# Graph attention and a routed FFN: edge keys ahead of the rest, W@[Wr, a] and bias by matmul, the leaky exponential as a larger of two, logits as columns of the aggregation

### Which function is being tuned?

```python
xt = layernorm(x)                                  # [625, 512]
h = xt @ W + b_w
e = leaky_relu((h @ a[:512])[dst] + (h @ a[512:])[src] + b_a, 0.2)
w = exp(e)
alpha = w / segment_sum(w, dst)[dst]
x = x + segment_sum(alpha[:, None] * h[src], dst)
xt = layernorm(x)
logits = xt @ Wr + br                              # 8 experts
G, idx = max(softmax(logits)), argmax(softmax(logits))
y = relu(xt @ W1[idx] + b1[idx]) @ W2[idx] + b2[idx]   # per row its own expert
out = x + G[:, None] * y
```

### What does the change do?

The edges come in 160 chunks of 125 instead of 157 of 128, each with two one-hot rows of 128 instead of 128 and 120, and one comparison makes the 16 rows of 8 chunks. The edges are loaded first by ScalarE's queue, cast, and transposed before x; keys are made from the transposed indices. x comes as one transfer of the last 13 rows of all blocks and three of 112 rows each. W·a and W·Wr are matmuls with a transposed W; the biases enter the projections by a matmul of a 33-row operand; copies of a and b_w on all partitions are not loaded. The score is the larger of exp(z) and exp(0.2 z), made from a bank that holds the repeated destination scores. h@Wr is 8 more columns of the aggregated matrix, so the logits come out of the aggregation, with a term for x made from xn@Wr, and the second transposes and logit matmuls go. Three experts' weights are loaded early, the fourth after the one-hots' space is free.

```diff
+CH = 125
+NCH = E // CH
+HC = NCH // 2
+WIN = 128
 GN = 100
 NG = -(-N // GN)
 NP = NG * GN
 GW = GN * NB
-WC = WIN * NB
-BAT = 5
-NBAT = -(-NCH // BAT)
-LATE_H = (24, 46)
-EARLY_AGG = (114,) * NB
-BUSY_START = 15
+BAT = 8
+NBAT = NCH // BAT
+RB = 15
+RING = RB * BAT
+OHW = 2 * WIN
+EARLY_FROM = 84
+LATE_HALVES = {8: 6, 24: 7, 40: 8, 56: 9}
+LARGER = {13: 0, 14: 1, 15: 2, 16: 3, 17: 4}
+WEIGH = {18: 0, 19: 1}
+ESLOTS = 4
+SMALL_AFTER = 8
...
+def window(c):
+    return 625 * (c // 32) + 156 * (c // 8 % 4) + 19 * (c % 8) - 52
+ONE, HWR, SDST, SSRC, XWR = D, D + 1, D + 9, D + 10, D + 11
...
+            xv = x.rearrange("(b p) n -> p b n", p=BP)
+            sp.dma_start(rows[XP:BP, :, 0:D], xv[XP:BP, :, :]).then_inc(x_tails, 16)
+            def load_x(i):
+                b0, b1 = GROUPS[i]
+                sp.dma_start(rows[0:XP, b0:b1, 0:D], xv[0:XP, b0:b1, :]).then_inc(x_loaded[i], 16)
+            load_x(0)
             for k in range(2):
                 sp.dma_start(wg[:, 2 * k:2 * k + 2, 0:D],
                              w_gnn[k * 256:(k + 1) * 256, :].rearrange("(k p) n -> p k n", p=128)).then_inc(wg_loaded[k], 16)
-            sp.dma_start(bw_bc[:, :], b_w.partition_broadcast(128)).then_inc(bw_loaded, 16)
-            sp.dma_start(ba_bc[:, :], b_a.partition_broadcast(128)).then_inc(ba_loaded, 16)
-            sp.dma_start(wr_sb[:, :, :], w_r.rearrange("(k p) n -> p k n", p=128)).then_inc(small_loaded, 16)
-            sp.dma_start(br_bc[:, :], b_r.partition_broadcast(BP)).then_inc(small_loaded, 16)
-            sp.dma_start(b1_row[:, :], b1.rearrange("e (k p) -> (e k) p", p=128)).then_inc(small_loaded, 16)
-            sp.wait_ge(fill_made, 1)
-            sp.dma_start(xs_dram.rearrange("(e p) r -> p e r", p=CAP),
-                         fill[:, :].unsqueeze(1).to_broadcast([128, NE, ROW])).then_inc(fill_stored, 16)
...
+            def exp_scores(k):
+                sdst = sdst_bank[0:BP, 0:NB * 128].rearrange("p (b n) -> p b n", b=NB)[:, :, 0:BP]
+                if k >= ESLOTS:
+                    act.wait_ge(wexp_ready, k - ESLOTS + 1)
+                nc.scalar.activation(wexp[:, k, 0:N].rearrange("p (b n) -> p b n", b=NB), sdst, ACT.Exp,
+                                     bias=hx[:, k, SSRC:SSRC + 1])
+                nc.scalar.activation(e_low[:, k % ESLOTS, :].rearrange("p (b n) -> p b n", b=NB), sdst, ACT.Exp,
+                                     bias=s_low[:, k:k + 1], scale=SLOPE).then_inc(exps_made, 1)
...
+            def make_keys():
+                dve.wait_ge(keys_turned, 1)
+                dve.wait_ge(consts_made, BANDS)
+                srcT, dstT = key_bank[0:CH, 0:NCH], key_bank[0:CH, NCH:2 * NCH]
+                link(nc.vector.tensor_scalar(hi_t[:, :], srcT, -(BP - 1) / 2, 1.0 / BP, ALU.add, ALU.mult))
+                link(nc.vector.tensor_scalar(hi_t[:, :], hi_t[:, :], TURN, None, ALU.add))
+                link(nc.vector.tensor_scalar(hi[:, :], hi_t[:, :], TURN, None, ALU.subtract))
+                twice = [CH, NCH, 2]
+                nc.vector.scalar_tensor_tensor(key_d[:, :, 0, :], hi[:, :].unsqueeze(2).to_broadcast(twice), -float(BP),
+                                               srcT.unsqueeze(2).to_broadcast(twice), ALU.mult, ALU.add)
+                link(nc.vector.scalar_tensor_tensor(keyT[:, 1, :], dstT, float(NB), hi[:, :], ALU.mult, ALU.add))
+                link(nc.vector.tensor_tensor(key_d[:, :, 1, :], keyT[:, 1, :].unsqueeze(2).to_broadcast(twice),
+                                             shift[0:CH, :].unsqueeze(2).to_broadcast(twice), ALU.subtract))
...
             def onehots(q):
-                n = min(BAT, NCH - q * BAT)
                 if q >= RB:
                     dve.wait_ge(onehots_free, q - RB + 1)
-                to = ring[:, (q % RB) * BAT:(q % RB) * BAT + n, :]
-                for s, c0, w in ((0, 0, CH), (1, CH, WC)):
-                    shape = [128, n, w // 2, 2]
-                    ins = nc.vector.tensor_tensor(
-                        to[:, :, c0:c0 + w].rearrange("p c (w t) -> p c w t", t=2),
-                        iota_b[:, 0:w].rearrange("p (w t) -> p w t", t=2).unsqueeze(1).to_broadcast(shape),
-                        key_d[:, s, q * BAT:q * BAT + n, :].unsqueeze(2).to_broadcast(shape), ALU.is_equal)
-                ins.then_inc(onehots_made, 1)
+                at = (q % RB) * BAT
+                shape = [CH, 2 * BAT, WIN // 2, 2]
+                nc.vector.tensor_tensor(
+                    ring[0:CH, at:at + BAT, :].rearrange("p c (s w t) -> p (c s) w t", s=2, t=2),
+                    iota_b[0:CH, :].rearrange("p (w t) -> p w t", t=2).unsqueeze(1).to_broadcast(shape),
+                    key_d[:, q * BAT:(q + 1) * BAT, :, :].rearrange("p c s t -> p (c s) t").unsqueeze(2).to_broadcast(shape),
+                    ALU.is_equal).then_inc(onehots_made, 1)
+            def larger(k):
+                dve.wait_ge(exps_made, k + 1)
+                nc.vector.tensor_tensor(wexp[:, k, 0:N], wexp[:, k, 0:N], e_low[:, k % ESLOTS, :],
+                                        ALU.max).then_inc(wexp_ready, 1)
...
+            def base_logits():
+                dve.wait_ge(minus_wr_ready, 1)
+                dve.wait_ge(sd1_ready, 1)
+                dve.wait_ge(h_copied, NB + 1)
+                shape = [BP, NB, NE]
+                nc.vector.tensor_tensor(base_m[:, :, :], mv[:, :, 0:1].to_broadcast(shape),
+                                        minus_wr[:, :].unsqueeze(1).to_broadcast(shape), ALU.mult)
+                link(nc.vector.tensor_tensor(base[:, :, :], hx[:, :, XWR:XWR + NE],
+                                             sd1[:, :].unsqueeze(2).to_broadcast(shape), ALU.mult))
+                link(nc.vector.tensor_tensor(base[:, :, :], base[:, :, :], base_m[:, :, :], ALU.subtract))
...
-                nc.vector.scalar_tensor_tensor(rows[:, b, 0:HH], pa[0:BP, 0:HH], den[:, b % 2, 1:2], rows[:, b, 0:HH],
+                nc.vector.scalar_tensor_tensor(rows[:, b, 0:HA], pa[0:BP, 0:HA], den[:, b % 2, 1:2], rows[:, b, 0:HA],
                                                ALU.mult, ALU.add)
-                nc.vector.scalar_tensor_tensor(rows[:, b, HH:D], pc[0:BP, 0:D - HH], den[:, b % 2, 1:2],
-                                               rows[:, b, HH:D], ALU.mult, ALU.add).then_inc(x2_ready, 1)
+                nc.vector.scalar_tensor_tensor(raw0[:, b, :], pc[0:BP, DEN + 1:HC2], den[:, b % 2, 1:2], base[:, b, :],
+                                               ALU.mult, ALU.add)
+                nc.vector.scalar_tensor_tensor(rows[:, b, HA:D], pc[0:BP, 0:D - HA], den[:, b % 2, 1:2],
+                                               rows[:, b, HA:D], ALU.mult, ALU.add).then_inc(x2_ready, 1)
...
-                dve.wait_ge(logits_done, b + 1)
                 dve.wait_ge(var_ready, NB + b + 1)
                 link(nc.vector.scalar_tensor_tensor(raw[:, b, :], minus_wr[:, :], rows[:, b, MEAN:MEAN + 1],
-                                                    logit_bank[0:BP, b * NE:(b + 1) * NE], ALU.mult, ALU.add))
+                                                    raw0[:, b, :], ALU.mult, ALU.add))
...
+            def weights_of_small():
+                for kb in range(KB):
+                    pe.wait_ge(wgT_ready, kb + 1)
+                    for j in range(KB):
+                        last = nc.tensor.matmul(ext_ps[:, kb * 10:kb * 10 + 10], wgT[:, kb, j, :], w_small[:, j, :],
+                                                start=(j == 0), stop=(j == KB - 1), skip_group_check=True)
+                last.then_inc(ext_done, 1)
...
-                    if i == 0:
-                        pe.wait_ge(wg_loaded[k // 2], 16)
-                    if i == 2 and k == 0:
-                        pe.wait_ge(wa_ready, 3)
-                    last = nc.tensor.matmul(h_bank[i % 3][0:BP, 0:HH], xnT[:, k, b * BP:(b + 1) * BP],
-                                            wg[:, k, t * HH:(t + 1) * HH], start=(k == 0), stop=(k == KB - 1))
-                last.then_inc(h_done, 1)
+                    nc.tensor.matmul(to, xnT[:, k, b * BP:(b + 1) * BP], wg[:, k, at], start=(k == 0), stop=False)
+                pe.wait_ge(bias_ready, t + 1)
+                nc.tensor.matmul(to, pick[:, :], brow_r[:, at], start=False, stop=True).then_inc(h_done, 1)
...
             def repeat_sdst():
                 for k in range(NB):
-                    pe.wait_ge(diag_ready, k + 1)
-                    to = sdst_bank[0:BP, k * BP:(k + 1) * BP] if k < 4 else sdst_last[0:BP, :]
-                    last = nc.tensor.matmul(to, ones_f[0:BP, 0:BP], diag[:, k, :], start=True, stop=True)
+                    pe.wait_ge(h_copied, copies(k, 1))
+                    last = nc.tensor.matmul(sdst_bank[0:BP, k * 128:k * 128 + BP],
+                                            hx[:, k, SDST:SDST + 1].to_broadcast([BP, BP]), ident[0:BP, 0:BP],
+                                            start=True, stop=True, skip_group_check=True)
```

(167 more changed lines are left out.)

500 lines of the change are left out of this document (216 added, 284 removed).

### What does the profiler show before the change?

One profiled execution on the slowest core, in us unless ns is written; L12 is line 12 of the kernel. 1 busy time (PEld: TensorE's weight loads), 2 busy tenths in 40 slices (PEclk: granted clock), 3 DMA queues, 4 the chain that ended last, 5 costly groups with the idle time before them and its releaser, 6 DMA issues.

```text
span 168.0 us, 2644 instructions
## 1 busy us (share of the span) xinstructions
PE 137.4 (82%) x953; PEld 118.9 (71%) x953; DVE 122.3 (73%) x280; ACT 54.0 (32%) x106; POOL 62.0 (37%) x91
## 2 busy tenths in 40 slices
PE   6514199997891869799999997889999999999940
PEld 6503087886781757688888996738989989899730
DVE  0332999999989998658788774116999999985810
ACT  3006254546167000010212012117836527457000
POOL 5202499799708900010532352000041451362031
PEclk9985559999997556999999999999999999999996
DMA  2597699999970000075012102299909999901011
GB/s 61 180 261 174 237 302 246 392 386 388 387 279 13 0 0 0 4 250 250 13 55 62 30 33 71 56 272 331 370 34 271 343 391 318 336 4 59 22 35 46
DMA packets 15235, 29.23 MB, mean 174 GB/s; under 512 B 2474, under 2 KB 2818, under 8 KB 15090
## 3 DMA queue, kind: packets, MB, share of 16 engines
q1 hardware_dynamic: 13116, 26.26, 46.4%
q0 software_dynamic: 1760, 2.58, 4.9%
q10 hardware_dynamic: 342, 0.16, 0.4%
HBM read 24.30 MB, written 5.51 MB: 177 GB/s over the span
## 4 chain that ended last, share of the span: by engine, by line
PE 51%; DVE 27%; DMA 13%; issue 3%; ACT 1%; SPq 1%; POOL 1%; POOLq 0%; DVEq 0%
DVE ring_xs L679 17%; PE pb L1158 15%; DMA rows<-in_x_dram 9%; PE pb L1038 8%; PE pb L1039 7%; PE pb L1179 4%; PE pb L1181 4%; PE pb L1180 4%; DMA xs_dram<-rows,slot_i 3%; PE pb L1084 2%; PE pb L1145 2%; DVE wexp_xsT L658 2%; PE pb L1115 2%; DMA ring_xs<-xs_dram 2%; DVE wt_fill L689 2%
## 5 line engine op out<-in xcount | busy, mean ns | idle before, releaser
L679 DVE TENSOR_TENSOR ring_xs<-iota_b,key_d 128x640 bf16<-128x640 bf16 (+1 forms) x64 | 36.2, 631 | 0.0
L459 POOL DMA_INDIRECT out_dram<-ring_xs x8 | 14.5, 1806 | 45.6 <-DVE ring_xs L869 45.6
L1158 PEld LDWEIGHTS pb<-wexp_xsT,w_sb 128*128 128x128 f32 x256 | 29.5, 192 | 0.4
L1158 PE MATMUL pb<-wexp_xsT,w_sb 128*128 128x128 f32 x256 | 29.7, 275 | 0.0
L959 PE MATMUL pb<-wg,xnT 128*125 128x257 f32 x80 | 19.2, 394 | 0.1
L1038 PE MATMUL pb<-hx,wt_fill 125*125 125x257 f32 x50 | 17.1, 426 | 2.0 <-DVE wt_fill L689 2.0
L863 DVE TENSOR_TENSOR w_lo<-w_sb,w_hi 128x2048 fp32r<-128x2048 f32 x7 | 16.0, 2286 | 3.0 <-ACT w_hi L604 3.0
L1009 PE MATMUL pb<-ring_xs 128*128 128x120 bf16 (+7 forms) x193 | 12.0, 225 | 6.3 <-ACT hx L521 3.6
L959 PEld LDWEIGHTS pb<-wg,xnT 128*125 128x125 f32 x80 | 15.2, 196 | 2.7 <-issue 0.4
L604 ACT CAST w_hi<-w_sb 128x2048 fp32r<-128x2048 f32 x7 | 13.3, 1905 | 11.2 <-PE pb L1181 11.2
L1009 PEld LDWEIGHTS pb<-ring_xs 128*128 128x128 bf16 x193 | 10.8, 108 | 8.0 <-ACT hx L521 3.8
(11 more groups left out here) (134 smaller groups left out, 243.7 us busy)
## 6 DMA issues: line engine op xcount, KB each, us to landing
w_sb<-in_L_ffn_W_dram SPq DMA_DIRECT2D x16, 1024.0 KB, 11.3
xs_dram<-wt_fill SPq DMA_DIRECT2D x1, 2068.0 KB, 11.8
ring_xs<-xs_dram SPq DMA_DIRECT2D x8, 258.5 KB, 4.5
ring_xs<-in_L_ffn_b_dram SPq DMA_DIRECT2D x1, 2048.0 KB, 7.1
rows<-in_x_dram SPq DMA_DIRECT2D x5, 250.0 KB
wg<-in_L_gnn_W_dram SPq DMA_DIRECT2D x2, 512.0 KB, 14.2
a_bc<-in_L_gnn_a_dram SPq DMA_DIRECT2D x1, 512.0 KB, 14.9
bw_bc<-in_L_gnn_b_w_dram SPq DMA_DIRECT2D x1, 256.0 KB, 14.5
```

What stands on the lines that cost most here:

```text
L459: pool.indirect_dma_start(out=out, out_offset=bass.IndirectOffsetOnAxis(ap=xs[:, e, TOK:TOK + 1].bitcast(U32), axis=0), in_=xs[:, e, 0:D], ...
L679: ins = nc.vector.tensor_tensor(to[:, :, c0:c0 + w].rearrange("p c (w t) -> p c w t", t=2), iota_b[:, 0:w].rearrange("p (w t) -> p w t", t ...
L1158: last = nc.tensor.matmul(to, w1_sb[:, e % WBUF, k, f * 128:(f + 1) * 128], xsT[:, e % 2, k, :], start=(k == 0), stop=(k == KB - 1))
```

### How long did it take before?

| | before |
|---|---|
| time, median of 3 | 169.84 us (168.09 to 169.99) |
| profiled execution, span | 168.0 us |
| TensorE busy | 137.4 us (82%) |
| VectorE busy | 122.3 us (73%) |
| ScalarE busy | 54.0 us (32%) |
| GpSimd busy | 62.0 us (37%) |
| mean granted TensorE clock | 0.909 |
| DMA | 29.23 MB, mean 174 GB/s |

### Did it help?

The kernel now needs 2.3% more time.

The kernel after takes 172.74 us (171.86 to 174.02) against 169.92 us before on the same chip: a ratio of 1.0231, 95% interval 1.0176 to 1.0285. On another chip it took 172.15 us against 169.59, ratio 1.0105 (1.0025 to 1.0184). It is slower by 1 to 2%, where 151 us was forecast. The executions of one kernel spread by up to 3.5%: a median is over all of them, a ratio with its interval only over those within about 1.5% of the fastest, and a profile shows a single one.

What follows compares the result with a forecast made beforehand. It took the kernel before to be bound by VectorE up to the first weighted band. It summed 169.84 - 11 (earlier aggregation) - 7 (aggregation and tail) - 1 to about 151 us, range 143 to 160.

Steps and rivals of the forecast that it cites:

- VectorE would need 12 us less for the one-hots and start them earlier: Before the first weighted band: 20 comparisons of about 1.2 us replace 36.2 us, some 12 us less, starting about 14 us earlier.
- The last score near 45 us and the first aggregation near 50 us: Scores through TensorE and ScalarE: last one near 45 us, first aggregation near 50 us instead of 60.79, 11 us gained.
- 7 us in the aggregation: Aggregation: TensorE loses transposes and logit products, VectorE becomes the limit; 1 us a block and 3 us in the tail.
- The tail: End of the aggregation, before the scatter that started at 102.97 us: 3 us saved, part of the 7 us.
- The expert stage stays at 65 us: Expert stage: stays at about 65 us; loading the fourth expert late costs nothing or 1 us.
- The way to be slower that was named: Chain to the scores at half clock throughout, aggregation past 66 us, about 173 us; slower by over 2% given 0.03.

### Why was the prediction wrong?

The change makes the kernel slower because nothing that it saves reaches the end. The aggregation starts at 64.84 us instead of 60.79 (at 62.65 us in a second profile), and from there to the last scatter it takes 42.2 us, as before. Of the 22 us between forecast and measurement, 15 lie ahead of the first aggregation and 7 between it and the scatter.

Two losses of some 9 us each do it, and taking either away alone makes the kernel faster than before. The first is new work on TensorE ahead of the scores: without the transposes of W and the products of W with Wr and a (W@[Wr, a]), which the scores and logits then lack, it took 163.15 us. The second is a stop at chunk 84 of the 160 chunks of counts, where the first destination block is aggregated: with this block behind the counts it took 163.88 us. The kernel before took 168.8 to 169.7 us beside them. From TensorE's first counts to the first residual the kernel after needs 33.1 us, and 24.9 us with the block behind the counts.

- **VectorE would need 12 us less for the one-hots and start them earlier: right, and worth nothing by itself.** 20 comparisons of 1.22 us replaced 36.2 us, and the first ran at 12.1 us. But VectorE then stood still for 17.6 us. It reads two small sums behind batch 8 of the 20, and TensorE makes them at 45 us, behind six half projections. Reading them behind batch 12 alone gave nothing (171.72 us), since ScalarE then was the limit: it copied four late halves of h, which TensorE projects among the counts, between the exponentials, and each copy waited for TensorE. With that order changed too it took 161.74 us, and the stretch from the sums to the first aggregation fell from 19.7 to 15.4 us. This takes the stop at chunk 84 away by another way (25.5 us from the first counts to the first residual), which is why the gains do not add.

- **The last score near 45 us and the first aggregation near 50 us: this step failed.** The last exponential ended at 60.5 us and the first aggregation began at 64.84. The forecast named the new work on TensorE but gave it no price, and it left out the order in which TensorE and ScalarE take it. With nothing changed but the transposes of W and the products W@[Wr, a] left out, counts began at 35.6 us instead of 46.2 (44.0 in the second profile). TensorE waited 4.2 us for 16 KB of Wr that stood last in its queue; behind the wait the clock was at its lower level (0.50 from 17 to 23 us), and the first projection took 3.55 us where others took 1.80. The products of 10 columns took 4.03 us, and the next projection 3.88. With the first need of Wr put behind the first projection the kernel took 167.52 us. With the exponentials ahead of the late copies the last of them ended 7.1 us behind the first counts instead of 14.3, so about half of the delay of the scores was ScalarE's order. Leaving W@[Wr, a] out brought the counts forward by 8.6 us on top of four edits of order.

- **7 us in the aggregation: the limit was named rightly, the sizes were off, and a new wait took the gain back.** VectorE is the limit there (9.00 of 10 us busy), and blocks follow each other by 5.06 us instead of 5.84 (last residual less first, by four), 3.1 us in all. The tail, from which 3 us were forecast, gave nothing: from the last residual to the scatter it was 7.4 us and is 7.5. Against that, from the first aggregation to the first residual it takes 14.5 us instead of 11.4. TensorE stands 4.3 us at chunk 84, runs the first block at a mean clock of 0.62, and only then counts the last 76 chunks (4.05 us), for which VectorE's last five bands wait. With the counts ahead of the block this stretch took 6.3 us, and the one to the scatter 34.5 us, 7.7 us less than before. That this is near the 7 us of the forecast is luck: 5.1 us of it come from a first block no longer held up by counts, which was not in the sum.

- **The expert stage stays at 65 us: right** (168.0 less 102.97, and 172.2 less 107.07, both 65).

- **The way to be slower that was named, half clock throughout, an aggregation past 66 us and 173 us in all, came near in its numbers and was half right in its mechanism.** The longer chain through TensorE and ScalarE did delay the scores. The clock was at its lower level in three stretches only (0.50 from 11 to 23, from 29 to 32 and from 65 to 70 us), and its mean over the profiled execution was no lower than before (0.915 and 0.909); the rest was the new work and the order of waits. Slower by over 2% had been given 0.03.

The four edits of order together (the small sums read later, the exponentials first, the first block behind the counts, the first need of Wr behind the first projection), with all the computation, took 160.40 us, ratio 0.947 (0.941 to 0.953) to the kernel before. There TensorE works without a gap from 41 to 59 us. Without W@[Wr, a] on top of that it took 152.42 us, and the first aggregation began at 50.7 us: the forecast of 50 us and 151 us is near what the kernel does without this work and these waits. What making these products elsewhere would cost was not tried.

### What carries over to other kernels?

When work moves from a half-idle engine to the busy one, walk its queue in order: each wait there also holds everything queued behind it, however ready that is. Put a wait that hangs on another engine behind work that is already possible (counts ahead of the first block, the projection ahead of the late operand), and read a small result only where it is needed, not in the middle of a run. And when two engines feed a third, look for the second limit before trying the first: here the stretch from the small sums to the first aggregation fell by nothing and by 2.2 us with either edit alone, and by 4.3 us with both.

### What did the runs show of the hardware?

- Matmuls of 10 moving columns followed each other every 114 ns with a granted clock of 1.00 (32 in 3.64 us). Behind 16 transposes of W and 32 of these the clock fell: from 23 to 29 us it was 0.50 with the four edits and 0.68 with TensorE kept busy in the wait, while TensorE was busy for 5.40 and 5.15 of the 6 us. With the transposes and the products left out it was 1.00 there, and TensorE busy throughout. The runs do not separate the kind of work from the stop of 0.85 us behind it.
- The same 16 KB transfer of Wr landed 4.0 us after its issue as the second in its queue, and between 9.7 and 13.2 us as the last of seven, from run to run. With its order on TensorE unchanged, the first counts started between 39.8 and 46.2 us; the clock behind the wait moved them as well as the landing (landed at 14.6 us with counts at 44.0, at 15.1 us with counts at 41.6).
